# Output bias added by GpSimd one turn later, behind the low halves of the turned attention output

### What is the reference?

```python
h = tok(x)                                    # token mixing, 32 samples x 256 rows x 256
h = concatenate([h, txt], axis=1)             # 32 samples x 384 rows x 256
h = h + attn(layernorm(h), Wo, bo)            # landmark attention, out @ Wo.T + bo
h = h + ffn(layernorm(h), W1, b1, W2, b2)     # two linear layers with routed LoRA, relu between
...
# attn ends with
out = out_unnorm / maximum(norm, 1e-10)
return out.reshape(b, n, 256) @ Wo.T + bo
```

### Which lines change?

The step `add_bias` moves from skew 0 behind the spread to skew 1 ahead of it, and its wait is for the low halves of this sample's OT (written by VectorE at the start of the turn) in place of the XN of two samples before. The wait for the loaded H stays.

```diff
             def add_bias(x):
                 po.wait_ge(h_loaded[x.par], dma_count(x))
-                if x.follows(2):
-                    po.wait_ge(xn_made.sem, xn_made.upto(x, back=2))
+                po.wait_ge(free["ot"].sem, free["ot"].upto(x))
                 po.tensor_tensor(H[:, x.par, :, :], H[:, x.par, :, :], bo[:, :].unsqueeze(1).broadcast_to([P, NT, M]),
                                  ALU.add).then_inc(hb_made.sem, 1)
 
-            pipeline(po, [(0, spread), (0, add_bias)], peel=6)
+            pipeline(po, [(1, add_bias), (0, spread)], peel=6)
```

### What does the profiler show before the change?

The page is one execution under the profiler, slowest core; times in us unless marked ns, Lnnn a source line. Parts: engine busy times, 40 slices in busy tenths (PEclk is TensorE's granted clock), DMA queues, the critical chain, the costliest instruction groups (busy, mean ns, idle before and its releaser), DMA issues. The chain is left out here.

```text
span 1737.6 us, 34876 instructions
## 1 busy us (share of the span) xinstructions
PE 1631.2 (94%) x11116; PEld 1583.7 (91%) x11116; DVE 1375.7 (79%) x4362; ACT 837.5 (48%) x1680; POOL 443.2 (26%) x534
## 2 busy tenths in 40 slices
PE   1599999999999999998599999999999999999997
PEld 1499999999999999998499999999999999999997
DVE  2488888888888888886688888889888887677673
ACT  1376667767667777766132333323333233333331
POOL 1344444444444444444100101101101011010100
PEclk9999999999999999999699999999999999999999
DMA  4221222221122222111201120101101011011110
GB/s 120 69 63 50 68 68 68 71 68 50 56 68 75 66 67 66 58 46 39 66 29 35 51 65 29 55 32 51 59 28 55 30 53 59 28 55 37 46 37 20
DMA packets 73659, 93.67 MB, mean 54 GB/s; under 512 B 32318, under 2 KB 51712, under 8 KB 73568
## 3 DMA queue, kind: packets, MB, share of 16 engines
q1 hardware_dynamic: 71616, 91.05, 17.3%
q10 hardware_dynamic: 1952, 1.66, 0.3%
HBM read 53.30 MB, written 39.39 MB: 53 GB/s over the span
## 5 line engine op out<-in xcount | busy, mean ns | idle before, releaser
L406 PE MATMUL bank<-w,b_hid 128*128 128x284 f32 x2304 | 324.4, 297 | 0.3 <-DVE b_hid L1717 0.2
L406 PE MATMUL bank<-b_xt,w 128*128 128x384 f32 x1536 | 317.8, 342 | 0.0
L406 PEld LDWEIGHTS bank<-w,b_hid 128*128 128x128 f32 x2304 | 309.0, 189 | 0.8 <-DVE b_hid L1717 0.7
L406 PEld LDWEIGHTS bank<-b_xt,w 128*128 128x128 f32 x1536 | 268.3, 189 | 0.0
L1638 ACT ACTIVATE b_hid<-bank 128x384 fp32r<-128x384 f32 x256 | 126.0, 492 | 259.9 <-PE bank L1573 259.9
L1672 POOL TENSOR_TENSOR b_yy<-b_yl,bz 128x272 f32<-128x272 f32 x32 | 23.2, 725 | 681.0 <-DMA b_yl<-y_spill 681.0
L1717 DVE SCALAR_TENSOR_TENSOR b_hid<-bank,b_hid 128x384 fp32r<-128x384 f32 x256 | 142.0, 555 | 22.5 <-ACT b_hid L1638 21.2
L662 PE MATMUL bank<-a_ew,a_ek 128*128 128x256 f32 x512 | 119.7, 388 | 16.0 <-ACT a_ek L785 16.0
L662 PEld LDWEIGHTS bank<-a_ew,a_ek 128*128 128x128 f32 x512 | 97.4, 195 | 29.5 <-ACT a_ek L785 16.7
L1066 DVE TENSOR_SCALAR a_ck<-bank,a_ln 128x384 f32<-128x384 f32 (+1 forms) x128 | 79.1, 622 | 53.9 <-PE bank L732 53.9
L925 POOL TENSOR_TENSOR a_ll<-a_kt,a_bd 128x128 fp32r<-128x128 f32 x128 | 107.4, 871 | 36.3 <-DVE a_kt L1038 36.3
(11 more groups left out here) (214 smaller groups left out, 3908.8 us busy)
## 6 DMA issues: line engine op xcount, KB each, us to landing
a_x<-in_x SPq DMA_DIRECT2D x64, 256.0 KB, 3.9
h_spill<-a_h SPq DMA_DIRECT2D x32, 384.0 KB, 4.2
pq_spill<-a_pq SPq DMA_DIRECT2D x32, 384.0 KB, 4.2
b_pq<-pq_spill SPq DMA_DIRECT2D x32, 384.0 KB, 3.4
b_h<-h_spill SPq DMA_DIRECT2D x32, 384.0 KB, 3.8
out<-b_out SPq DMA_DIRECT2D x32, 384.0 KB, 2.5
a_h<-in_txt SPq DMA_DIRECT2D x32, 128.0 KB, 2.0
a_pk<-in_w SPq DMA_DIRECT2D x1, 568.0 KB, 3.6
```

What stands on the lines that cost most here:

```text
L406: mm = pe.matmul(out, a, b, start=start and n == 0, stop=stop and n == len(passes) - 1)
```

### How fast was the old version?

| what | value |
|---|---|
| median of 3 runs | 1739.1 us (1737.16 to 1740.21) |
| profiled execution | 1739.47 us, span of the profile 1737.6 us |
| TensorE matmul (PE) busy | 1631.2 us, 94% |
| VectorE (DVE) busy | 1375.7 us, 79% |
| ScalarE (ACT) busy | 837.5 us, 48% |
| GpSimd (POOL) busy | 443.2 us, 26% |
| TensorE clock granted, mean | 0.987 of full speed |

### What did the forecast say?

The prediction took TensorE as nearly always busy in the output phase, with one regular gap waiting for XN. Closing it gave 1739.1 - 10.5 = 1728.6, say 1728 us, range 1722.5 to 1734.5.

### Faster or slower?

The edit saved 0.98% of the run time.

The changed kernel takes 1722.72 us (median of 4 runs, 1721.18 to 1726.02) against 1738.85 us for the kernel before, measured beside it (median of 4 runs): a ratio of 0.9902, with a 95% interval of 0.9888 to 0.9916. That is 16.1 us less by the medians, 17.0 by the ratio (0.0098 x 1738.85).

A forecast was written before the change was run, and what follows sets the result against it.

The forecast's parts named there:

- the two engines exclude each other: Output phase: GpSimd's 1.85 us bias add holds up VectorE's three-column inverse-deviation step, 1.58 us instead of 0.15, some 1.43 us a turn.
- evictions pass beside the add: Add's new place, behind the low halves of OT: VectorE's PSUM evictions there keep their time, as one of 0.56 us did.
- the whole gap closes: TensorE's wait for XN: deviation chain ends some 1.4 us earlier, more than the 0.37 us average wait, so the wait disappears.
- the size of the gap: TensorE's wait for XN in the output phase: 9.5 us in 29 turns, 10.5 us in all 32.
- May be somewhat longer: Caveat on TensorE's wait for XN: the gap is modelled, so it may exceed the 10.5 us taken off the kernel time.

### Why was the prediction right in its mechanism and wrong in its size?

**The main cause.** Before, GpSimd's bias add (1.85 us) ran when H had landed, which was in the middle of VectorE's chain of inverse-deviation steps. One step of 128 x 3 values, usually 0.15 us, then took 1.58 us in the turn read and ended with the add. XN came that much later, and TensorE stood 0.57 us a turn before it could turn XN. The change puts the add beside evictions of PSUM, which it does not hold up, and TensorE's wait for XN is gone. The number that shows it as a cause: with an add of the same operands put back into the old place of the changed kernel, into a tile that nothing reads, the kernel took 1740.02 us, against 1740.61 for the kernel before in the same comparison (ratio 0.9995); without it the changed kernel took 1722.72, against 1738.85 for the kernel before in its own (ratio 0.9902).

**Right: the two engines exclude each other.** The prediction read it from one pair of rows, a tiny step that ended with the add. Adds put into the old place of the changed kernel show it at each length. The hold-up in the table is the time of the held step less its usual 0.15 us, as a mean over those turns between 900 and 1700 us in which a step of the chain met the add (27 or 28 of 29); a turn is read from the starts of TensorE's weight loads of XN.

| add in the old place | an add's us | hold-up, us | a turn, us | kernel, us | ratio to the kernel before | over the changed kernel, us |
|---|---|---|---|---|---|---|
| none (the changed kernel) | - | - | 26.54 | 1722.72 | 0.9902 | 0 |
| 384 columns of H + H | 0.83 | 0.53 | 26.54 | 1721.95 | 0.9897 | -0.9 |
| 768 columns of H + H | 1.47 | 1.15 | 26.75 | 1728.08 | 0.9927 | 4.3 |
| 768 columns, H + bias row | 1.84 | 1.52 | 27.10 | 1740.02 | 0.9995 | 16.2 |
| 1536 columns of H + H | 2.75 | 2.43 | 27.98 | 1762.4 | 1.0123 | 38.4 |

The last column is the difference of the ratios times 1738.85 us, good to some 3 to 5 us. In the turn read of the changed kernel, XN is ready 0.89 us before TensorE's weight load comes to it. A hold-up within that costs nothing. Beyond about 0.95 us, a figure fitted to these runs and a little more than the slack read, each us of hold-up costs about a us of the turn: the last three turns are 0.21, 0.56 and 1.44 us longer than that of the changed kernel, where 0.20, 0.57 and 1.48 us of hold-up lie beyond 0.95. In 29 turns that is 6.1, 16.2 and 41.8 us, against 4.3, 16.2 and 38.4 measured. With the longest add only half of TensorE's new standing time is a wait for XN; the other half is a wait for evictions of the hidden layer that VectorE does behind the held step (18.9 and 17.9 us between 930 and 1650 us). The Trainium skill, "SBUF — State Buffer", section "Who interferes with whom", states that VectorE and GpSimd contend only for the one pair of SBUF ports that they share, an exclusive lock, and that a VectorE instruction with two SBUF inputs contends with a GpSimd instruction that reads SBUF. The traces here agree: the held step has two SBUF inputs, takes 1.58 us and ends with the add.

**Right: evictions pass beside the add.** The prediction counted on them to keep their time. The hidden layer's evictions, with one operand in PSUM, took 543 to 559 ns before and 544 to 560 ns after, over all 256, though the add now runs beside two of them each turn; the add stayed at 1.85 us. The same section of the Trainium skill states that a VectorE instruction with at most one SBUF input, outside the modes that use two ports, does not contend with GpSimd; these rows agree.

**Right: the whole gap closes.** The prediction said that the chain would end 1.4 us a turn earlier, more than TensorE waited for XN. After, TensorE's matmuls are busy 500.00 of 500 us in the middle of the output phase (493.23 before), and no wait for XN is left. The rest of the 1.4 us became slack, the 0.89 us a turn above.

**Wrong: the size of the gap.** The prediction said "the whole gap should close: 9.5 us in 29 turns, 10.5 us in all 32", from the matmuls' row in the list of waits between 900 and 1700 us. The gain was 16.1 us (ratio 0.9902). The term that was mis-sized is the gap. The row of TensorE's weight loads in the same list has 16.0 us in 28 waits for the same releaser, 0.57 us each, and the turn went from 27.12 to 26.54 us, 0.58 us. The matmuls' row shows 9.5 us in 26 waits, 0.37 us each: the ends of matmuls are modelled, and a part of the standing time lies inside their busy time. Put into the prediction's own sum, 16.0 us in 29 turns are 17.7 in 32 and give 1721.4 us. "May be somewhat longer" saw the fault without reading the row that sized it. The Trainium skill, "Perfetto Trace Analysis", section "Identifying the Most-Contended Engine", says that the share of matmul busy time is no good measure of how near TensorE is to its limit, and names that of weight loads as one of two to use instead. The page speaks of busy shares and not of waits, and this trace agrees in both: in the 500 us before, the weight loads left 12.4 us free and the matmuls 6.8, where a turn shorter by 0.58 in 27.12 us is 10.7.

**Not read: the wait is the change.** To put the add one turn later and ahead of the spread does nothing alone. With only the old wait put back, for XN of two samples before, the kernel took 1739.9 us, a ratio of 0.9995 to the kernel before: the sequence on GpSimd is the same, and the wait for the low halves of OT is what keeps the add away from the deviation chain.

### What carries over to other kernels?

Look for tiny VectorE steps whose time in the timeline is many times their usual one and ends with a GpSimd instruction: they are busy time in the profile, but they are a wait, and if a chain hangs on them, a wait of GpSimd that starts it beside PSUM evictions can remove the cost without removing work, as it did here. Size TensorE's lost time by the waits of its weight loads, and check it against the length of a turn; here 0.57 us a turn by the loads was right and 0.37 by the matmuls was not. A collision costs only what goes beyond the slack behind it, so shortening GpSimd's instruction enough should do as well as moving it; that was not tried with the bias add itself, but with a second add of 0.83 us in the old place nothing was lost.

### What did the runs show that was not expected?

GpSimd's add of 768 columns took 1.47 us when both inputs were the same contiguous row of H, and 1.85 us when one was the bias row read three times; 384 columns took 0.83 us and 1536 columns 2.75 us. Which of the two differences, the repeated row or the second tile, makes the 0.38 us was not tried.

The spread of solutions, 0.73 us on GpSimd, holds up the deviation chain as well: a step of it takes 0.65 us beside the spread at 1219.62 in the changed kernel. It stays inside the slack and costs nothing, as TensorE is busy throughout.
